# Attention and a butterfly feed-forward: the step products in float32r parts on two row halves, the layer's other work moved beside the attention steps

**Profile.** The page is one execution under the profiler, slowest core; times in us unless marked ns, Lnnn a source line. Parts: engine busy times, 40 slices in busy tenths (PEclk is TensorE's granted clock), DMA queues, the critical chain, the costliest instruction groups (busy, mean ns, idle before and its releaser), DMA issues.

```text
span 1038.5 us, 16682 instructions
## 1 busy us (share of the span) xinstructions
PE 909.4 (88%) x4804; PEld 301.8 (29%) x4804; DVE 773.2 (74%) x1646; ACT 595.8 (57%) x689; POOL 211.9 (20%) x217
## 2 busy tenths in 40 slices
PE   4628279879999999999899989898989999999996
PEld 2411022212222222222222222222222222234874
DVE  6629357858788888787878878787878787866673
ACT  2530045537566666566656666666656565677674
POOL 3637999930000000000000000000000000002564
PEclk9865578879999999998989998989999999999998
DMA  4334421410101101010101010101010102000111
GB/s 123 117 126 158 150 69 65 132 46 22 37 26 35 38 19 52 6 54 3 54 3 54 3 54 3 54 3 54 3 54 3 54 3 66 16 5 30 53 34 42
DMA packets 36913, 50.02 MB, mean 48 GB/s; under 512 B 5139, under 2 KB 27924, under 8 KB 35734
## 3 DMA queue, kind: packets, MB, share of 16 engines
q1 hardware_dynamic: 33330, 39.60, 12.6%
q0 software_dynamic: 2592, 9.44, 2.7%
q10 hardware_dynamic: 964, 0.66, 0.3%
HBM read 36.18 MB, written 13.11 MB: 47 GB/s over the span
## 4 chain that ended last, share of the span: by engine, by line
PE 58%; DMA 17%; SPq 12%; DVE 5%; issue 3%; POOL 2%; ACT 2%; POOLq 0%; DVEq 0%; ACTq 0%
PE ps L997 18%; PE ps L969 18%; PE ps L983 16%; DMA kx<-k_parts 12%; SPq L264 7%; DMA k_parts<-qkp 4%; SPq L335 2%; SPq L267 2%; DVE mx L761 2%; PE ps L1118 2%; PE ps L1112 2%; DMA qx<-mrow 1%; PE ps L1072 1%; POOL qkp L424 1%; POOL rstd L401 0%
## 5 line engine op out<-in xcount | busy, mean ns | idle before, releaser
L761 DVE TENSOR_REDUCE mx<-ps 128x1 f32<-128x512 f32 x1024 | 650.1, 684 | 182.1 <-PE ps L969 180.6
L596 ACT ACTIVATE pr<-ps 128x1024 f32<-128x1024 f32 x512 | 498.4, 1022 | 356.2 <-PE ps L983 356.2
L969 PE MATMUL ps<-kx,qx 72*128 72x512 bf16 x1024 | 375.2, 409 | 66.2 <-DMA kx<-k_parts 58.2
L983 PE MATMUL ps<-qx,kx 75*128 75x512 bf16 x1024 | 316.9, 393 | 24.9 <-DMA qx<-mrow 24.2
L997 PE MATMUL ps<-pr,vg 128*9 128x512 f32 x2048 | 284.8, 630 | 0.0
L969 PEld LDWEIGHTS ps<-kx,qx 72*128 72x128 bf16 x1024 | 82.0, 99 | 397.2 <-DVE mx L761 249.7
L483 POOL TENSOR_TENSOR ve<-mv,eps_c 128x8 f32<-128x8 f32 (+1 forms) x17 | 3.5, 206 | 735.2 <-DVE mv L833 728.9
L983 PEld LDWEIGHTS ps<-qx,kx 75*128 75x128 bf16 x1024 | 99.9, 101 | 145.9 <-DMA qx<-mrow 25.0
L997 PEld LDWEIGHTS ps<-pr,vg 128*9 128x9 f32 x2048 | 30.5, 88 | 110.2 <-issue 98.6
L1118 PE MATMUL ps<-wdn,qkf 128*128 128x128 f32 x256 | 32.6, 278 | 0.8 <-ACT qkf L618 0.8
L1118 PEld LDWEIGHTS ps<-wdn,qkf 128*128 128x128 f32 x256 | 30.1, 192 | 2.5 <-ACT qkf L618 2.0
(11 more groups left out here) (100 smaller groups left out, 410.2 us busy)
## 6 DMA issues: line engine op xcount, KB each, us to landing
qx<-q_parts SPq DMA_DIRECT2D x96, 96.0 KB
kx<-k_parts SPq DMA_DIRECT2D x48, 192.0 KB
wst<-L_ffn_up_weights POOLq DMA_DIRECT2D x9, 512.0 KB, 7.1
wst<-L_ffn_down_weights POOLq DMA_DIRECT2D x9, 512.0 KB, 4.1
q_parts<-qkp SPq DMA_DIRECT2D x12, 256.0 KB
k_parts<-qkp SPq DMA_DIRECT2D x12, 256.0 KB
v_ones<-vst SPq DMA_DIRECT2D x4, 576.0 KB
vg<-v_ones SPq DMA_DIRECT2D x16, 144.0 KB, 6.4
```

The costliest lines, as they stand in the source:

```text
L596: nc.scalar.activation(pr[:, n % 4, :, :], ps[:, 2 + 2 * j:4 + 2 * j, :], ACT.Exp).then_inc(exp_done, 1)
L761: nc.vector.tensor_reduce(mx[:, u % 2, col, k % 2:k % 2 + 1], ps[:, ROT[n % 3], :], AX.X, ALU.max).then_inc(max_read, 1)
L969: nc.tensor.matmul(ps[:, ROT[n % 3], :], qx[0:PROD, slot, qhalf, h, qt * P:(qt + 1) * P], kx[0:PROD, slot, h, half * 512:(half + 1) * 512] ...
L983: last = nc.tensor.matmul(ps[:, 2 + 2 * j + h, :], kx[0:ROWS, slot, 2 * j + h, kt * P:(kt + 1) * P], qx[0:ROWS, slot, half, 2 * j + h, :], ...
```

**Old kernel.**

| what | value |
|---|---|
| measured time, median of 3 | 1036.47 us (1032.97 to 1037.69) |
| span of the profiled execution | 1038.5 us |
| PE busy | 909.4 us, 88% |
| DVE busy | 773.2 us, 74% |
| ACT busy | 595.8 us, 57% |
| POOL busy | 211.9 us, 20% |
| granted PE clock, 500 to 800 us | 0.94 |
| maxima reduction, x1024 | 650.1 us busy, 684 ns mean |
| exponential, x512 | 498.4 us busy, 1022 ns mean |
| maxima products, x1024 | 375.2 us busy |
| score products, x1024 | 316.9 us busy |
| v products, x2048 records | 284.8 us busy |

**Task.**

```python
def layernorm(x):
    return (x - mean(x)) / sqrt(var(x) + 1e-5)
def attn(x):                       # no 1/sqrt(d) inside the softmax
    q, k, v = split(x @ W_qkv + b_qkv, 3)
    energy = einsum('bqhe,bkhe->bqhk', q, k)
    a = softmax(energy) / sqrt(128)
    return einsum('bihv,bvhd->bihd', a, v).reshape(B, N, E) @ W_out + b_out
def ffn(x):
    h = butterfly(x @ W_exp + b_exp, up_weights)
    h = butterfly(gelu(h + up_bias), down_weights)      # exact gelu
    return h @ W_con + b_con + down_bias
x = x + layernorm(attn(layernorm(x)))
x = x + layernorm(ffn(layernorm(x)))
```

**Change tried.**

- Steps, loops: the hardware loops are gone; all 256 steps are written out.
- q and k are split in two parts of type float32r in place of three bf16 parts, so a product has 2 x 2 x 8 = 32 rows (33 with a row of zeros, 35 with the two parts of the negated maximum). Two heads lie side by side, one in partitions 0 to 34 and one in 64 to 98, and their products are issued as neighbours. The count of products of a step, four for maxima and four for scores, stays.
- v is weighed in float32 as before, but each key tile in two halves of 256 queries (but for the first tile of a unit), with a score pair and a maxima pair between the halves.
- Only batch 0 is projected ahead of the steps. The projection of batches 1 to 3, the feed-forward weights and all blocks but the last go beside the steps, one small piece after a step; their tiles take turns with the maxima in the same three banks.
- POOL takes over all normalisations beside the steps; outputs of the units move SBUF to SBUF; v stays in SBUF; the maxima run 13 steps ahead.
- Gelu is one call over 128 x 2048 per block, beside the steps.

```diff
-PARTS = 3
+PARTS = 2
-ROWS = PROD + PARTS
+SROWS = PROD + 1
+ROWS = SROWS + PARTS
+HALF = P // 2
-LEAD = 12
+LEAD = 13
+FRONT = {3: ("un", 0), 5: ("un", 1), 7: ("at", 0), 8: ("y", 0), 21: ("x1", 0), 22: ("h", 0), 23: ("h", 1),
+         24: ("h", 2), 25: ("h", 3), 29: ("z", 0), 30: ("z", 1), 31: ("z", 2)}
+PREP = {9: ("xt", 0), 10: ("xt", 1), 13: ("qk", 0), 14: ("qk", 1), 15: ("qk", 2), 16: ("qk", 3),
+        17: ("v", 0), 18: ("v", 1)}
...
+            def max_pair(c, k):
...
+                for side in range(2):
+                    bank_read(ring.before("max", c, k, side))
+                for side in range(2):
+                    nc.tensor.matmul(ps[:, ring.bank("max", c, k, side), :],
+                                     sides(qx, SROWS, side)[:, g, j, t * P:(t + 1) * P],
+                                     sides(kx, SROWS, side)[:, g, j, k * 512:(k + 1) * 512],
+                                     start=True, stop=True).then_inc(max_scores, 1)
...
+            def weigh_v(s, part):
+                u, kt = s // STEPS, s % STEPS
...
+                if kt == 0 and part == 1:
+                    return
+                t = slice(0, QH) if kt == 0 else slice(part * QH // 2, (part + 1) * QH // 2)
...
+                for h in range(HG):
+                    last = nc.tensor.matmul(ps[32 * h:32 * h + VW, 6, t], vst[:, b % 2, kt, g, h, :],
+                                            pr[:, 2 * (s % 2) + h // 2, h % 2, t],
+                                            start=(kt == 0), stop=(kt == STEPS - 1 and part == 1))
...
-            with pe.Fori(0, TURNS - 1) as turn:
-                turn_pe(turn, False)
-            turn_pe(TURNS - 1, True)
...
+            for s in range(TOTAL):
+                score_pair(s, 0)
+                if s + LEAD < TOTAL:
+                    max_pair(s + LEAD, 0)
+                if s > 0:
+                    weigh_v(s - 1, 0)
+                score_pair(s, 1)
+                if s + LEAD < TOTAL:
+                    max_pair(s + LEAD, 1)
+                if s > 0:
+                    weigh_v(s - 1, 1)
+                what = beside(s)
+                if what is not None:
+                    fill_beside(*what)
+            weigh_v(TOTAL - 1, 0)
+            weigh_v(TOTAL - 1, 1)
+            for what in LAST:
+                fill_beside(*what)
```

The exponentials on ACT with the block's gelu beside them:

```diff
+                if s % BSTEPS == 26 and s > BSTEPS:
+                    gelu(s // BSTEPS - 1)
...
+            def gelu(t):
+                act.wait_ge(beside_by_act, ring.done["h", t, HC - 1])
+                nc.scalar.activation(hb[:, :, :], hb[:, :, :], ACT.Gelu).then_inc(gelu_done, 1)
```

More of the change, by code:

```diff
@@ L9 @@
 FP32 = mybir.dt.float32
-BF16 = mybir.dt.bfloat16
+FP32R = mybir.dt.float32r
 ALU = mybir.AluOpType
@@ L20 @@
 NG = H // HG
-GROUPS = B * NG
 KT = N // P
@@ new lines, with __init__, add, bank @@
+LAST = [("z", BLOCKS - 2, 3), ("un", BLOCKS - 1, 0), ("un", BLOCKS - 1, 1), ("at", BLOCKS - 1, 0),
+        ("y", BLOCKS - 1, 0), ("x1", BLOCKS - 1, 0)] + [("h", BLOCKS - 1, c) for c in range(HC)] + [
+        ("z", BLOCKS - 1, tt) for tt in range(BT)]
+class Ring:
+    def __init__(self):
+        self.place, self.full, self.done, self.owner = {}, {}, {}, []
+        self.counts = {"max": 0, "dve": 0, "act": 0, "qk": 4, "v": 2, "beside": 0}
+    def add(self, kind, *key):
+        n = len(self.owner)
+        by = READER.get(kind, "act")
+        self.counts[by] += 1
+        self.place[(kind, *key)] = n
+        self.done[(kind, *key)] = self.counts[by]
+        if kind != "max":
+            self.counts["beside"] += 1
+            self.full[(kind, *key)] = self.counts["beside"]
+        self.owner.append((by, self.counts[by]))
+    def bank(self, *key):
+        return ROT[self.place[key] % len(ROT)]
+    def before(self, *key):
+        n = self.place[key] - len(ROT)
+        return self.owner[n] if n >= 0 else None
@@ new lines, in count_ring, with pair @@
+def count_ring():
+    ring = Ring()
+    def pair(c, k):
+        for side in range(2):
+            ring.add("max", c, k, side)
+    for c in range(LEAD):
+        pair(c, 0)
+        pair(c, 1)
+        if c == STEPS + 1:
+            ring.add("m", 0, 0)
+    for s in range(TOTAL):
+        if s + LEAD < TOTAL:
+            pair(s + LEAD, 0)
+            pair(s + LEAD, 1)
+        what = beside(s)
+        if what is not None:
+            ring.add(*what)
+    for what in LAST:
+        ring.add(*what)
+    return ring
@@ new lines, in load_unit, with load_m_rows @@
+            def load_unit(u):
+                b, half, g = u // (2 * NG), u // NG % 2, u % NG
+                if half == 0:
+                    sp.wait_ge(k_stored, KST * (b + 1))
+                    load_k(b, g)
+                sp.wait_ge(q_stored[half], QST * (b + 1))
+                load_q(b, half, g)
+            def load_m_rows(u):
+                sp.wait_ge(beside_by_act, ring.done["m", u, 0])
+                for side in range(2):
+                    sp.dma_start(qx[side * HALF + SROWS:side * HALF + ROWS, u % NG]
+                                 .rearrange("i j t -> i (j t)").bitcast(FP32),
+                                 mrow[side * MCOLS // 2:(side + 1) * MCOLS // 2, :]).then_inc(m_loaded[u % 2], 16)
@@ new lines, in _ @@
+            store_k(0, 0, 1, first_k)
+            sp.wait_ge(first_k, KST)
+            load_k(0, 0)
+            store_k(0, 1, NG, k_stored)
+            store_q(0, 0, 1, NG, q_stored[0])
+            load_unit(1)
+            load_unit(2)
+            load_unit(3)
+            load_m_rows(0)
+            store_q(0, 1, 0, NG, q_stored[1])
+            for u in range(UNITS):
+                if u >= 1:
+                    if u + 3 < UNITS:
+                        sp.wait_ge(exp_scores, 2 * STEPS * u)
+                        load_unit(u + 3)
+                    move_o(u - 1)
+                if u + 1 < UNITS:
+                    load_m_rows(u + 1)
+                b = u // (2 * NG) + 1
+                if u % (2 * NG) == 2 and b < B:
+                    store_k(b, 0, NG, k_stored)
+                    store_q(b, 0, 0, NG, q_stored[0])
+                    store_q(b, 1, 0, NG, q_stored[1])
+                if u % NG == 1 and u // NG >= 2:
+                    store_res(u // NG - 2)
@@ new lines, in batch_xn @@
+            def batch_xn(b):
+                pool.wait_ge(rstd_ready, b + 1)
+                if b == 1:
+                    pool.wait_ge(xt_mm0, 2)
+                else:
+                    pool.wait_ge(beside_mm, ring.full["xt", b - 1, 1])
+                for t in range(KT):
+                    last = nc.gpsimd.tensor_scalar(xn[:, t, :], x_all[:, b * KT + t, :], mv[:, b, t, 0:1],
+                                                   rstd[:, b, t:t + 1], ALU.subtract, ALU.mult)
+                last.then_inc(xn_ready, 1)
@@ new lines, in _ @@
+            pool.wait_ge(consts_ready, 5)
+            for side in range(2):
+                r = side * HALF + PROD
+                nc.gpsimd.memset(qx[r:r + 1, :, :, :].rearrange("p g j t -> p (g j t)").bitcast(FP32),
+                                 0.0).then_inc(zeros_ready, 1)
+                pool.wait_ge(zeros_ready, side + 1)
+                if side == 0:
+                    batch_rstd(0)
+                    pool.wait_ge(rstd_ready, 1)
+            nc.gpsimd.memset(vst[:, :, :, :, :, :].rearrange("p s t g h c -> p (s t g h c)"),
+                             math.sqrt(E)).then_inc(vones_ready, 1)
@@ L428, in _ @@
+            for b in range(1, B):
+                batch_rstd(b)
+            batch_xn(1)
             steps = [0]
@@ new lines, in add_y @@
+            def add_y(t):
+                pool.wait_ge(mv_y, t + 1)
+                scale(0)
+                for tt in range(BT):
+                    last = nc.gpsimd.tensor_scalar(yb[:, tt, :], yb[:, tt, :], mv3[:, 0, tt, 0:1],
+                                                   rs3[:, 0, tt:tt + 1], ALU.subtract, ALU.mult)
+                last.then_inc(y_normed, 1)
+                pool.wait_ge(y_normed, t + 1)
+                nc.gpsimd.tensor_tensor(x_all[:, t * BT:(t + 1) * BT, :], x_all[:, t * BT:(t + 1) * BT, :],
+                                        yb[:, :, :], ALU.add).then_inc(x1_ready, 1)
@@ new lines, in norm_x1, with add_z @@
+            def norm_x1(t):
+                pool.wait_ge(mv_x1, t + 1)
+                scale(1)
+                if t > 0:
+                    pool.wait_ge(beside_mm, ring.full["x1", t - 1, 0])
+                for tt in range(BT):
+                    last = nc.gpsimd.tensor_scalar(x1n[:, tt, :], x_all[:, t * BT + tt, :], mv3[:, 1, tt, 0:1],
+                                                   rs3[:, 1, tt:tt + 1], ALU.subtract, ALU.mult)
+                last.then_inc(x1n_ready, 1)
+            def add_z(t):
+                pool.wait_ge(mv_z, t + 1)
+                scale(2)
+                for tt in range(BT):
+                    last = nc.gpsimd.tensor_scalar(y2[:, tt, :], y2[:, tt, :], mv3[:, 2, tt, 0:1],
```

(212 more changed lines are left out.)

1031 lines of the change are left out of this document (329 added, 702 removed).

**Outcome.** Run time went up by 29.5%.

| what | before | after |
|---|---|---|
| measured time, median | 1034.9 us (1032.97 to 1037.69, 4 runs) | 1355.0 us (1338.9 to 1365.7, 4 runs) |
| ratio to before, 95% interval | | 1.295 (1.284 to 1.306) |
| span of the profiled execution | 1038.5 us | 1359.9 us |
| granted PE clock, 500 to 800 us | 0.94 | 0.61 |

The account below looks back on a forecast made before the run. DVE was to replace PE as the limit, at 2.95 us a step: 88 us to first scores + 717 us for 243 steps + 33 us for the last 13 + 45 us for the last block = 883 us; predicted 890 us, range 835 to 975.

Parts of the forecast that it names:

- Before the change, PE sets the pace and a step costs 2.82 us at full clock: Steps before the change: 1.05 us of v products plus 1.77 us for eight bf16 products, 0.22 us each.
- The clock: PE in the steps: no term of its own; the clock of 0.94 was read from 500 to 800 us before.
- Float32r runs at the bf16 rate and the halves run together, so that eight products take 0.9 us: Maxima and score products, two heads on separate row halves: eight take about 0.9 us, against 1.77 us before.
- PE needs less than 2.5 us a step, so DVE becomes the limit, at 2.95 us with all waits: Steps: PE 0.9 + 1.1 + about 0.45 us; DVE 2.8 us, plus 0.15 us for shared banks and gelu.
- First scores at 88 us: Start, one batch prepared: 13 steps of maxima behind a start near 50 us; first scores at 135 us before.
- 45 us for the last block: End: one block's serial chain, in place of the feed-forward phase, takes about 45 us.
- Float32r no faster than float32: Rival for the products: 3.9 us of products, 5.4 us a step, some 1,500 us in all; slower overall had 0.09.
- halves do not overlap: Rival for the row halves: PE needs 3.3 us a step, time near 970 us; no chance of its own given.

**Why the prediction was wrong.**

**The main cause.** The forecast was 890 us, range 835 to 975; it came out as 1355 us. The changed kernel's products use 33 and 35 rows of each 64-row half of the array, where the kernel before used 72 and 75 of 128, and with so few rows TensorE is at its lower clock (1.2 GHz) for most of the steps although it is busy. With nothing changed but rows of zeros that fill each half to 62 and 64 rows, the kernel took 1110.8 us (1109.4 to 1115.1) in place of 1355 us, and its mean clock was 0.91 in place of 0.64. In the other direction, the kernel before with its bf16 products cut to 33 and 35 rows took 1572.9 us in place of 1035 us at a mean clock of 0.55 (one run). The zeros change no result and add no time at a given clock (2.12 us for a half step at the lower level with and without them), so 1355 - 1111 = 244 us is what the fall of the mean clock from 0.91 to 0.64 costs here; from the two faster runs of the changed kernel it is 233 us. The type has a part in it too: with 33 and 35 rows, but the operands read as bf16, the kernel took 1160.3 us at a mean clock of 0.786 (one run), some of that by shorter products. So few rows are shown to be enough for the low clock, and filling them to undo it; how much the float32r type adds to their effect is not settled.

**How the traces show it.** The clock falls in both kernels with a wait of PE; one difference is what follows. Windows of the kernel before (stretch, length, busy us of PE, weight loads, DVE, ACT and POOL, clock, DMA share, GB/s), around a wait for the next group's k:

```profile
516.00:520.00 4.00, 1.47 (x8) 0.51 (x12) 1.31 (x4) 1.34 (x2) 0.00 (x0) 0.97 0.11 44
520.00:524.00 4.00, 4.00 (x15) 1.04 (x8) 2.40 (x7) 1.29 (x2) 0.00 (x0) 0.50 0.00 0
524.00:528.00 4.00, 3.92 (x17) 0.80 (x16) 2.00 (x5) 1.44 (x3) 0.00 (x0) 0.68 0.00 0
528.00:532.00 4.00, 4.00 (x28) 1.05 (x26) 3.48 (x8) 2.87 (x4) 0.00 (x0) 1.00 0.01 3
```

and of the kernel after, around a gelu:

```profile
544.00:548.00 4.00, 0.90 (x8) 0.51 (x4) 0.90 (x3) 3.97 (x5) 0.00 (x0) 0.81 0.00 0
548.00:552.00 4.00, 4.00 (x25) 1.14 (x25) 2.58 (x4) 2.21 (x4) 0.00 (x0) 0.50 0.01 4
552.00:556.00 4.00, 4.00 (x25) 1.04 (x24) 2.19 (x4) 2.12 (x3) 0.00 (x0) 0.50 0.02 4
```

In the first, the steps alone bring the clock back within 8 us. In the second PE is busy without a gap and the clock stays at 0.50 until 577 us; from 219 to 318 us it stayed there for 99 us. All 25 rises between 180 and 1300 us come during a piece beside the steps with 128 rows or within a step after it, as here in the timeline of the kernel after:

```profile
528.73 2.08 PE L955 MATMUL ps<-x1t,up_y 128*128 128x512 f32 x2
530.74 0.79 PE L884 MATMUL ps<-qx,kx 35*128 35x512 f32 x2
...
532.86 0.51 PE L884 MATMUL ps<-qx,kx 35*128 35x512 f32 x2
533.20 0.40 PE L871 MATMUL ps<-kx,qx 33*128 33x512 f32 x2
533.53 0.62 PE L903 MATMUL ps<-pr,vst 128*9 128x256 f32 x8
```

Not every piece brings one: of the four that start at 555.96, 562.46, 568.96 and 575.46 us only the last is followed by a rise. The other difference is that the clock is lost more often. In the kernel before, every fall from 200 to 1000 us goes with a wait of 2 us or more for k. In the kernel after, only 7 of the 24 falls in the steps go with a wait of 3 us or more; the others go with waits of 0.4 to 1.2 us, as here one of 0.48 us (windows and timeline):

```profile
341.00:345.00 4.00, 3.30 (x30) 1.19 (x33) 3.89 (x10) 2.71 (x4) 0.00 (x0) 1.00 0.30 96
345.00:349.00 4.00, 3.55 (x16) 1.15 (x8) 2.44 (x8) 2.35 (x3) 2.50 (x4) 0.51 0.21 66
...
344.16 0.50 PE L871 MATMUL ps<-kx,qx 33*128 33x512 f32 x2 [0.48 <-DVE mx L690]
```

With the rows filled the clock falls with short waits too (1.09 us before 613.90 us), but 15 times and not 24, and it is back after at most 7 us each time in the steps. So it is above all the way back that few rows take away.

The Trainium skill, "TensorE: Matmul & The Clock Gate", section "What's actually happening", says that "the default state is throttled, and activity releases the throttle", with two levels, 1.2 and 2.4 GHz, chosen by how busy PE has been. The two levels agree with the stretches at 0.50 and 1.00 above. That being busy suffices does not agree: with 33 and 35 rows PE was busy for 300.00 of 300 us at 0.50. The measurement decides.

**Step by step.**

- *Before the change, PE sets the pace and a step costs 2.82 us at full clock.* Right.
- *The clock.* This step failed. The forecast carried no term for it: it took every duration at the upper level, as if 0.94 would stay, since PE's busy share would remain high. The busy share did (283.65 of 300 us); the clock went to 0.61, because the products use few rows. A step at the lower level takes 4.24 us against 2.70 us at the upper.
- *Float32r runs at the bf16 rate and the halves run together, so that eight products take 0.9 us.* Half right. Two float32r products on the two halves do overlap: 0.33 us at full clock against 0.57 us for two over all 128 rows one after the other. But they don't reach the bf16 rate: read as bf16, a score pair takes 0.24 us. A score pair and a maxima pair take 533.53 - 532.86 = 0.67 us together, so the eight products take 1.34 us. The difference goes with the weight loads: 96 and 99 ns each in bf16, 190 and 197 ns in float32r with the rows filled; that they cause it is not shown. The Trainium skill, "TensorE: Matmul & The Clock Gate", section "Measured speedup vs the span model", gives a packed group about the time of one product; the bf16 pair (0.24 us, one product 0.22 us) agrees with that, the float32r pair (0.33 us, one product 0.28 us) less well.
- *PE needs less than 2.5 us a step, so DVE becomes the limit, at 2.95 us with all waits.* DVE's own share was right, PE's was not, even with the clock held up. With the rows filled (107 steps from 400 to 800 us) DVE is busy 303.3 us, 2.84 us a step against the 2.8 us forecast. PE at full clock needs by estimate 1.34 us for the eight products, 2 x 0.55 us for v and 0.57 us for the pieces beside (their groups sum to 60.7 us over 107 steps), 3.0 us in all and so more than DVE. In steps without a piece DVE does set the pace (2.70 us). In the others PE runs pieces and products one after the other; and pieces and maxima share three banks, so PE also waits for DVE's other work on them (7.6 us in all for the splits of q and k, 6.5 us for the divisions). Neither engine hides the other in full: a step costs 3.74 us, 0.46 us of it PE waiting.
- *First scores at 88 us.* They came at 119.85 us, 32 us later: the first maxima started at 64.27 us behind the load of k and not near 50 us, ran at the lower clock with PE waiting some 0.84 us for DVE before each pair, and PE then waited 11.2 us for the maximum's rows. Before they came at 135.37 us, so the gain was 16 us.
- *45 us for the last block.* It took about 55 us (1305 to 1360), 14.1 us of it one wait of PE for POOL's normalisation.
- *The rivals.* "Float32r no faster than float32" at 1,500 us did not happen, and "halves do not overlap" at 970 us didn't either. The kernel got slower, to which the forecast gave a chance of 0.09, for a reason that was not among them.

**The sum again.** Profiled, 1360 = 120 (start) + 1185 (256 steps, 4.63 us each) + 55 (end). With the rows filled the steps take from 119.6 to about 1053 us, 3.65 us each. Of the miss of 465 us, about 244 us are the clock, about 180 us the cost of a step that was set too low even with the rows filled (3.65 us against 750 / 256 = 2.93 us, times 256), and about 42 us start and end.

**Still open.** Why reading the same numbers as bf16 raised the clock part of the way (0.786, 1160.3 us, one run) is not settled. It shows that rows are not the only thing on which the clock depends. Nor is it shown that rows as such count, and not rows times columns of the array: the v products use all 128 rows, but nine columns, in every one of these kernels, also in the one that stayed at 0.50 for 600 us. Nor was it tried whether a few 128-row products per step would hold the clock up as the zero rows do.

**What to carry to other kernels.**

Before a product is packed into fewer rows, treat the granted clock as a term of the sum: look in the trace at what PE runs while the clock is high, and ask whether the new mix still uses as many rows. If the clock stays at 0.50 while PE shows no gap, filling the operands with rows of zeros cost nothing at a given clock here and is the first thing to try (1355 to 1111 us). And a piece of work put "beside" a loop is free only on an engine that has slack; on PE, here as busy as the limit, each piece adds its own time.

**What the runs showed of the hardware.**

- The rows in use bear on whether TensorE's clock comes back: with 33 and 35 rows, bf16, one after the other, 600 us of unbroken busy time at 0.50; with 72 and 75 rows the same program ran at 0.94 (500 to 800 us). Rows that hold zeros on one side count as rows in use (mean clock 0.64 without them, 0.91 with them).
- Falls of the clock went with waits of PE as short as 0.48 us (33 and 35 rows, at 345 us) and 1.09 us (62 and 64 rows, at 614 us); in the kernel before, each fall from 200 to 1000 us went with a wait of 2 us or more.
- A float32r product of 512 columns over 128 rows took 0.28 us at the upper clock where a bf16 one over 72 rows took 0.22 us; its weight load took 192 and 196 ns against 99 and 101 ns.
- Two bf16 products on the two row halves took 0.24 us together at the upper clock, two float32r ones 0.33 to 0.36 us.
